# One core: an attention and mixture-of-experts layer, with TensorE's expert program as a loop and the planes copied inside SBUF

**Trace summary.** One profiled execution on the slowest core, in us unless ns is written; L12 is line 12 of the kernel. 1 busy time (PEld: TensorE's weight loads), 2 busy tenths in 40 slices (PEclk: granted clock), 3 DMA queues, 4 the chain that ended last, 5 costly groups with the idle time before them and its releaser, 6 DMA issues.

```text
span 827.0 us, 22038 instructions
## 1 busy us (share of the span) xinstructions
PE 716.2 (87%) x7190; PEld 482.7 (58%) x7190; DVE 547.6 (66%) x1478; ACT 425.8 (51%) x933; POOL 475.8 (58%) x599
## 2 busy tenths in 40 slices
PE   0368888888888988778999999999999999999995
PEld 0234555555555655445787776778767555555553
DVE  5466887878686868744666654545555577777776
ACT  2246776767576756553666554545545233333331
POOL 3568688677767653786333332223323677777774
PEclk9778999999999999998999999999999999999998
DMA  9565668576766665645777667575754344444433
GB/s 259 166 195 147 214 174 237 167 240 180 217 176 194 200 196 134 205 140 114 189 185 181 164 147 160 147 167 154 173 141 121 90 148 144 136 141 143 138 110 114
DMA packets 146942, 137.45 MB, mean 166 GB/s; under 512 B 70496, under 2 KB 126560, under 8 KB 146848
## 3 DMA queue, kind: packets, MB, share of 16 engines
q1 hardware_dynamic: 125104, 78.44, 35.6%
q0 software_dynamic: 20880, 57.44, 24.0%
q10 hardware_dynamic: 864, 0.28, 0.2%
HBM read 60.87 MB, written 60.82 MB: 147 GB/s over the span
## 4 chain that ended last, share of the span: by engine, by line
PE 31%; SPq 17%; POOL 17%; issue 13%; DMA 9%; DVE 8%; ACT 4%; ACTq 0%; POOLq 0%; DVEq 0%
POOL arena L642 16%; PE bank L1221 16%; SPq L458 10%; SPq L450 4%; PE bank L1381 3%; DMA arena<-arena 3%; DVE arena L1027 3%; DMA arena<-xs_d 2%; PE bank L1309 2%; PE bank L1332 2%; PE bank L1323 2%; DMA arena<-in_jrow 1%; ACT arena L704 1%; PE bank L1560 1%; SPq L455 1%
## 5 line engine op out<-in xcount | busy, mean ns | idle before, releaser
L1221 PE MATMUL bank<-whi,arena 128*128 (+1 forms) x1376 | 323.2, 293 | 16.2 <-ACT arena L710 7.4
L1221 PE MATMUL bank<-wlo,arena 128*128 (+1 forms) x688 | 201.2, 292 | 0.0
L632 POOL DMA_DIRECT2D y_d<-arena x144 | 77.8, 540 | 177.7 <-DVE arena L1152 97.0
L1221 PEld LDWEIGHTS bank<-whi,arena 128*128 128x128 f16 x1376 | 135.5, 98 | 61.6 <-ACT arena L710 9.6
L642 POOL DMA_INDIRECT arena<-y_d,slot x128 | 134.3, 1049 | 41.7 <-issue 38.7
L1027 DVE TENSOR_REDUCE arena<-bank 128x2 bf16<-128x512 f32 (+1 forms) x192 | 123.4, 684 | 52.4 <-PE bank L1332 47.2
L704 ACT ACTIVATE arena<-bank 128x512 f32<-128x512 f32 x192 | 104.4, 592 | 83.4 <-PE bank L1332 79.0
L1136 DVE SCALAR_TENSOR_TENSOR arena<-bank,arena 128x176 f32<-128x176 f32 x144 | 49.2, 341 | 116.9 <-ACT arena L800 116.0
L1221 PE MATMUL bank<-xhi,whi 128*128 128x512 f16 (+1 forms) x272 | 94.2, 346 | 3.1 <-DVE arena L1019 2.4
L1221 PE MATMUL bank<-xlo,whi 128*128 128x512 f16 (+1 forms) x272 | 94.1, 346 | 0.0
L1221 PE MATMUL bank<-xhi,wlo 128*128 128x512 f16 (+1 forms) x272 | 93.9, 345 | 0.0
(11 more groups left out here) (188 smaller groups left out, 1342.4 us busy)
## 6 DMA issues: line engine op xcount, KB each, us to landing
y_d<-arena POOLq DMA_DIRECT2D x144, 128.0 KB, 2.3
qk_d<-arena SPq DMA_DIRECT2D x96, 128.0 KB
arena<-qk_d SPq DMA_DIRECT2D x64, 192.0 KB
whi<-in_wall SPq DMA_DIRECT2D x8, 608.0 KB, 7.4
wlo<-in_wall SPq DMA_DIRECT2D x8, 608.0 KB
arena<-xs_d SPq DMA_DIRECT2D x35, 128.0 KB, 2.2
arena<-in_x SPq DMA_DIRECT2D x16, 256.0 KB
base_d<-arena SPq DMA_DIRECT2D x16, 256.0 KB
```

The source lines that it names most:

```text
L632: nc.gpsimd.dma_start(y_v[i * U + u], yb[:, u]).then_inc(ys_done[u], 16)
L1221: last = mm(dst, a, b, start=start and n == 0, stop=stop and n == 3 * len(pairs) - 1, **more)
```

**Timings so far.**

- time, median of 3 runs: 831.75 us (824.87 to 832.9)
- profiled execution: 828.74 us, span 827.0 us
- TensorE: 716.2 us busy, 87%
- VectorE: 547.6 us busy, 66%
- GpSimd: 475.8 us busy, 58%
- ScalarE: 425.8 us busy, 51%
- DMA queue q1: 125104 packets, 78.44 MB, 35.6% of 16 engines
- mean granted clock of TensorE: 0.962

**Computes.**

```python
xn = layernorm(x)                                   # x: 16 x 256 x 256, f32
# attention: 16 heads of 16, latent keys and values
c = xn @ w_dkv.T                                    # 128 wide
q, k, v = xn @ w_q.T, c @ w_uk.T, c @ w_uv.T
scores = q @ k.T * scale + alibi                    # causal
attn = softmax(scores) @ v @ w_o.T
# feed-forward on 4096 rows
top4 = top_k(softmax(xn @ gate_w.T), 4)             # 16 experts, weights made to sum to 1
sparse = sum_e combine[:, e] * ((silu(xn @ g_e.T) * (xn @ u_e.T)) @ d_e.T)     # inner width 176
shared = sigmoid(xn @ vec.T) * ((silu(xn @ G.T) * (xn @ U.T)) @ D.T)           # inner width 704
out = x + attn + shared + sparse
```

**Change tried.**

- SyncE copies each plane from SBUF to SBUF: twelve copies of 16 partitions for each batch in place of six to DRAM and four back. qk_d is gone; the heads' rows of w_q and w_uk are permuted on the host to fit. The copies of a batch are all issued ahead of its peaks.
- VectorE takes up `logits_out` and `places_out` between the two row maxima of superstep 5, `top_places` in superstep 0 and `top_masks` in superstep 3.
- The supersteps end one batch earlier. The outputs of batch 15 (turning them, normalising, turning them back, projecting) are laid between the four tiles of the experts' first round, in a bank of the row scores (BANK_N[1]); SyncE loads the first expert tiles one batch earlier in its program.
- TensorE's expert program is unrolled for the first three rounds and then a loop over the other 33, three rounds in a pass, with waits and expert columns from registers; a column row of `texp` is padded by four.

The core of the diff:

```diff
@@ -428,14 +427,13 @@
-            def planes_out(m, w, hl, planes, done):
-                for c, p in enumerate(planes):
-                    sp.dma_start(qk_d[m % 2, w, c].rearrange("d i e t -> i d (e t)"), hl[:, p]).then_inc(done, 16)
-            def planes_in(m, w, dst, landed):
-                for e in range(2):
-                    sp.dma_start(dst[64 * e:64 * e + 48, m % NBUF],
-                                 qk_d[m % 2, w, :, :, :, e].rearrange("c d i t -> (c d) i t")).then_inc(landed, 16)
+            def planes(m, hl, dst, part, cs, landed):
+                for c in cs:
+                    for e in range(2):
+                        at = 64 * e + HD * c
+                        sp.dma_start(dst[at:at + HD, m % NBUF],
+                                     hl[:, part, e * S:(e + 1) * S]).then_inc(landed, 16)
@@ -468,21 +466,18 @@
                 if m < B:
+                    if m >= NBUF:
+                        sp.wait_ge(t_ps, 12 * (m - NBUF) + 12)
                     sp.wait_ge(khi_done, m + 1)
+                    planes(m, khl, kT, 0, (0, 2), k_in)
                     sp.wait_ge(klo_done, m + 1)
-                    planes_out(m, 1, khl, (0, 1, 0), k_out)
+                    planes(m, khl, kT, 1, (1,), k_in)
                     sp.wait_ge(qhi_done, m + 1)
+                    planes(m, qhl, qT, 0, (0, 1), q_in)
                     sp.wait_ge(qlo_done, m + 1)
-                    planes_out(m, 0, qhl, (0, 0, 1), q_out)
+                    planes(m, qhl, qT, 1, (2,), q_in)
...
                     peaks_in(n, 0)
-                if m < B:
-                    if m >= NBUF:
-                        sp.wait_ge(t_ps, 12 * (m - NBUF) + 12)
-                    sp.wait_ge(k_out, 48 * m + 48)
-                    planes_in(m, 1, kT, k_in)
-                    sp.wait_ge(q_out, 48 * m + 48)
-                    planes_in(m, 0, qT, q_in)
@@ -490,9 +485,7 @@
                     expert_weights(n)
-                if n == 17:
-                    sp.wait_ge(t_ps, 12 * B)
-                    sp.wait_ge(v_done, B)
+                if n == B:
@@ -513,10 +506,14 @@
+            sp.wait_ge(t_ps, 12 * B)
...
                 shared_piece(i)
+                if i == 1:
+                    sp.wait_ge(base_done, B)
+                    sp.dma_start(base_d[B - 1].rearrange("p (t h) -> p t h", t=QT), base).then_inc(bs_done, 16)
@@ -718,13 +715,13 @@
                 if m >= 1:
-                    act.wait_ge(k_out, 48 * m)
+                    act.wait_ge(k_in, 96 * m)
...
                 if m >= 1:
-                    act.wait_ge(q_out, 48 * m)
+                    act.wait_ge(q_in, 96 * m)
@@ -816,7 +814,13 @@
             steps = (silu, inner_hi, rows_out)
-            expert_rounds(act, steps, shared_weights_hi, rows_kept)
+            def last_outputs(u):
+                if u == 2:
+                    outputs_hi(B - 1)
+            outputs_kept(B - 1, 1)
+            expert_rounds(act, steps, shared_weights_hi, rows_kept, last_outputs)
@@ -1086,6 +1091,11 @@
                         row_max(gu)
+                    if s == 5 and pos == 0:
+                        if n % 2 == 0 and 0 <= n // 2 + 1 < NG:
+                            logits_out(n // 2 + 1)
+                        if n % 2 and (n + 1) // 2 < NG:
+                            places_out((n + 1) // 2)
@@ -1099,8 +1109,6 @@
                         slots(n // 2)
-                    if s == 5 and 0 <= gp - 1 < NG:
-                        logits_out(gp - 1)
@@ -1108,12 +1116,9 @@
                             top_values(gp)
+                            top_places(gp)
                         if s == 3:
-                            top_places(gp)
-                        if s == 4:
                             top_masks(gp)
-                        if s == 5:
-                            places_out(gp)
@@ -1151,7 +1156,17 @@
-            expert_rounds(dve, (inner, inner_lo, rows_out), shared_weights_lo)
+            def last_outputs(u):
+                if u < 2:
+                    rows_out_of(B - 1, u)
+                elif u == 2:
+                    outputs_lo(B - 1)
+                else:
+                    base_rows(B - 1)
+            base_rows(B - 2)
+            expert_rounds(dve, (inner, inner_lo, rows_out), shared_weights_lo, None, last_outputs)
@@ -1300,8 +1315,8 @@
                 if u == 0:
-                    pe.wait_ge(k_in, 32 * n + 32)
-                    pe.wait_ge(q_in, 32 * n + 32)
+                    pe.wait_ge(k_in, 96 * n + 96)
+                    pe.wait_ge(q_in, 96 * n + 96)
@@ -1432,14 +1447,17 @@
                 pe.wait_ge(osb_done, 2 * n + 2)
+                if n == B - 1:
+                    pe.wait_ge(max_done, 12 * B)
...
                     pe.wait_ge(klo_done, n + 4)
-                elif n >= 1:
+                elif 1 <= n < B - 1:
                     pe.wait_ge(base_done, n)
+                dst = bank[BANK_X[1] if n < B - 1 else BANK_N[1]]
                 for b in range(4):
-                    last = nc.tensor.transpose(bank[BANK_X[1]][:, b * P:(b + 1) * P],
+                    last = nc.tensor.transpose(dst[:, b * P:(b + 1) * P],
@@ -1517,16 +1535,22 @@
-            pe.wait_ge(base_done, B)
+            def last_outputs(u):
+                if u < 2:
+                    outputs_turned(B - 1, u)
+                elif u == 2:
+                    outputs_back(B - 1)
+                else:
+                    projected(B - 1)
+            pe.wait_ge(base_done, B - 1)
...
             def experts(i, b):
-                pe.reg_load(offs[b], texp[0:1, i * U:(i + 1) * U])
+                pe.reg_load(offs[b], texp[0:1, bass.ds(i * U, U)])
@@ -1580,21 +1604,28 @@
                     n = i * U + u - k
-                    if k == 1 and u == 2 and i + 1 < last_round:
+                    if k == 1 and u == 2 and not (isinstance(i, int) and i >= last_round):
                         experts(i + 1, (b + 1) % BODY)
-                    if not 0 <= n < SLOT_TILES:
+                    if isinstance(i, int) and not 0 <= n < SLOT_TILES:
...
+            assert last_round % BODY == 0
             experts(0, 0)
-            for i in range(last_round):
+            for i in range(BODY):
                 for u in range(U):
-                    take(i, u, i % BODY)
+                    take(i, u, i)
+                    if i == 0:
+                        last_outputs(u)
+            with pe.Fori(1, last_round // BODY) as r:
+                for b in range(BODY):
+                    for u in range(U):
+                        take(r * BODY + b, u, b)
             for u in range(2):
-                take(last_round, u, last_round % BODY)
+                take(last_round, u, 0)
@@ -1669,7 +1700,7 @@
     def by_parity(w):
-        return w.reshape(HEADS // 2, 2, HD, -1).transpose(1, 0, 2, 3).reshape(H, -1)
+        return w.reshape(HEADS // 2, 2, HD, -1).transpose(1, 2, 0, 3).reshape(H, -1)
```

More of the change, by code:

```diff
@@ L106, in build @@
     base_d = nc.dram_tensor("base_d", (B, P, QT * H), F32, kind="Internal").ap()
-    qk_d = nc.dram_tensor("qk_d", (2, 2, 3, 16, 8, 2, S), F16, kind="Internal").ap()
     y_d = nc.dram_tensor("y_d", (SLOT_TILES * P, H), F32, kind="Internal").ap()
@@ L139, in build @@
         zslot = sb("zslot", [P, E], I32)
-        texp = sb("texp", [1, SLOT_TILES], I32)
+        texp = sb("texp", [1, SLOT_TILES + U], I32)
         trow = sb("trow", [1, SLOT_TILES], I32)
@@ L238, in build @@
         held = [view(at + i * PIECE, [PIECE])[0] for at in (1024, 1024 + CH, 7168) for i in range(CH // PIECE)]
-        a = 11280
+        a = 8704
         sg, a = view(a, [2, I])
@@ L306, in build @@
         qlo_done = sem("qlo_done")
-        k_out = sem("k_out")
-        q_out = sem("q_out")
         k_in = sem("k_in")
@@ L370, in supersteps, with expert_rounds @@
         def supersteps():
-            for g in range(-STEPS - 3, STEPS * (B + 2) + 1):
+            for g in range(-STEPS - 3, STEPS * (B + 1)):
                 yield g, g // STEPS, g % STEPS
-        def expert_rounds(eng, steps, between, rows=None):
+        def expert_rounds(eng, steps, between, rows=None, tail=None):
             last = SLOT_TILES // U
@@ L394, in expert_rounds @@
                         take(i, u, k)
+                    if i == 0:
+                        tail(u)
                 between(i)
@@ L459, in tile_in @@
                   .then_inc(xg_in[u], 16)
-            for n in range(-1, B + 3):
+            for n in range(-1, B + 2):
                 m = n + 1
@@ L750, in outputs_hi @@
                     act.wait_ge(wo_ps, n)
-                nc.scalar.activation(ohi.rearrange("p k t -> p (k t)"), bank[BANK_X[0]][:, :], ACT.Copy).then_inc(ohi_done, 1)
+                back = bank[BANK_X[0] if n < B - 1 else BANK_N[1]]
+                nc.scalar.activation(ohi.rearrange("p k t -> p (k t)"), back[:, :], ACT.Copy).then_inc(ohi_done, 1)
             for g, n, s in supersteps():
@@ L970, in tiles_out @@
                 dve.wait_ge(tl_ps, 1)
```

(17 more changed lines are left out.)

**After the run.** Change in run time: -3.3%.

The changed kernel takes 802.12 us (median of 10 runs, 800.16 to 803.39), the kernel before 830.39 us in the same session (10 runs, 824.63 to 837.63). The ratio is 0.9666, 95% interval 0.9634 to 0.9699: 28.3 us less. The runs also lie closer together: 3.2 us apart in place of 13.0.

A forecast was written before the change was run, and what follows sets the result against it. The prediction took TensorE to bound all three stages. From 831.75 us, attention -17, transition -5, experts +5 and shared stage unchanged gave 815 us, 8 times in 10 between 799 and 834.

The forecast's parts named there:

- Attention, forecast -17 us: Attention: dropping the planes' DRAM trip and routing earlier frees up to 24 us of TensorE waits; new waits leave -17.
- Transition, forecast -5 us: Attention to experts: last outputs between expert tiles start experts near 370, not 379.48, after GpSimd's last scatter; -5 us net.
- Experts, forecast +5 us: Expert stage, without slack: looping TensorE's program takes nothing away, adds eleven back edges and register arithmetic per wait; +5 us.
- half a microsecond: Experts: assumed cost of one loop back edge, read from ScalarE's idle times near 1 us across its loop edges.
- the way to 843 us: Experts, strongest counter-case: wait registers limit TensorE's sequencer, 0.25 us for each of 132 looped tiles, +33; no separate chance.

**Why the prediction stayed in its range, and where it was wrong.**

Forecast: 815 us, 799 to 834; measured: 802.12 us. Direction and range held, but the forecast gain was 17 us and the measured one 28.3, and the sum came that near by luck: the transition lost 5.4 us where 5 were to be gained, the experts gained 5.5 where 5 were to be lost, and the two errors cancel. The main causes of the measured 28.3 us are two. One is the new way of the planes, the stacked queries and keys that SyncE's queue brings for each batch: with the planes alone sent through DRAM again the kernel took 813.0 us, 10.9 more. The other is TensorE's looped expert program: unrolled again, the kernel took 812.19 us, 10.1 more. The routing order is worth at most some 2 us (804.32 us without it, within the scatter of the runs), the interleaved outputs nothing that can be measured (799.82 us without them, at the same ratio to the kernel before). That makes 23.2 us; the rest, some 5 us, no run assigns. Parts undone one at a time need not add up, since each may hide a wait of another; that is argued and not shown.

- **Attention, forecast -17 us from two waits of 15.3 and 8.5 us.** From first to last row score the traces show 17.6 us less, and another 4.5 us ahead of the first row score, which the forecast had left out. The size was right by luck, the split was not. With the planes alone through DRAM again the wait ahead of the row scores came back (17.3 us), but first to last row score grew by only 10.4 us. The 8.5 us ahead of the position matmuls, for VectorE's routing, were not on the path between them: in the old order 5.9 us of that wait came back, yet first to last row score took 292.6 us, against 295.2 with the new order. So some 7 of the 17.6 us are assigned by no run; the two parts were not undone together. What the routing order gains is at the start, where the first row score comes at 35.1 us and not at 40.4.
- **Why the planes gain: the short trip and the early place, only together.** The place is that in SyncE's program, where the planes of the next batch stand ahead of or behind the first peaks (the row maxima) of the running one. Copies inside SBUF behind the peaks took 854.25 us, the DRAM trip ahead of the peaks 855.0 us, the DRAM trip behind the peaks 813.0 us, and the copies ahead of the peaks 802.12 us. SyncE's queue issued its copies one behind the other, about 0.7 us each. Twelve copies behind the peaks (8.55 us of issuing) land too late for the next batch's row scores, which wait 47.8 us in all. Six writes and four reads ahead of the peaks make the peaks late, and the key scores wait 55.3 us: SyncE's queue stands 28.3 us for the writes to land, and 26.5 us for the low halves, which the copies need not wait for before the high halves go out. That these two waits are what makes the place dear for the DRAM trip is read from the trace; writes issued piece by piece, as the copies are, were not tried. The forecast saw the shorter trip and not the place.
- **Transition, forecast -5 us from laying the last outputs between expert tiles: wrong.** It gave nothing. The first expert matmul did come 28.6 us sooner, 5.3 us more than attention's end. But in the first round VectorE waits 5.32 us for GpSimd's slot move (30 short operations that work out the rows' places, behind its scatters), and TensorE 4.58 us for VectorE. From the last scatter to the end of that wait it is 24.0 us with the outputs interleaved and 24.0 us with them first. Between the end of attention and expert tile 12 the changed kernel even loses 5.4 us: attention's end had moved by 23.3 us, GpSimd's chain by only 18.2. With the shared weights' first pieces converted a round later, so that VectorE need not wait for the slot move, the kernel took 797.83 us, 4.3 us less. Even then the chain holds TensorE once more, for 3.43 us three tiles later, because GpSimd's first stores of expert rows stand behind the same slot move. The forecast named the last scatter (363.12 us before the change) as a condition, and missed the operations behind it.
- **Experts, forecast +5 us for the loop: the wrong sign, and the largest miss.** A pass of the loop takes 20.61 us, the shortest unrolled passes 20.58: beside them the back edge and the register waits show as 0.03 us a pass, not half a microsecond. That also answers the way to 843 us by 0.25 us for the registers of each tile, which would be 3 us a pass. The half microsecond had no ground: the idle times of ScalarE that it was read from (1.06 us, twice) are waits for TensorE and hold no price of an edge. Unrolled, TensorE's program is slower by 8.3 us in the experts and 2.5 us behind them; over eight middle passes it is 175.84 us against 164.89. In the trace 7.5 us are waits for tile loads between 400 and 600 us (0 looped), beside 17 instruction fetches of 16 KB on queue q8 (0 looped), and the slowest transposing load takes 6.2 us to land, not 4.3. The forecast took the experts of the kernel before for a stage almost without gaps, though its trace has 5.9 us of waits for tile loads between 382 and 630 us, and looked at what a loop adds but not at what the unrolled program costs.

That unrolling costs the time in the experts is shown. How, is only read from the traces. In the two unrolled kernels 14 of 17 stalls of small packets (over 0.6 us in place of 18 ns) begin within 2 us behind the start of a fetch; the nine kernels with the loop have no fetch in the same stretch and 0 to 3 stalls each, the longest of 1.06 us against 1.84. Around the fetch at 578.0 us TensorE stood 2.07 us, and its granted clock was 0.50 for 3 us behind that. Two probes did not settle it. An added copy of 16 KB in each round (800.68 us) travelled as 1 KB packets, and unrolling the other engines' programs (800.31 us) made no further fetch of 16 KB, only five packets of 8 KB on q14.

The 2.5 us of the shared stage do not all belong to the loop. From the last turn to the end the unrolled kernels took 189.0 us, with 16.1 us (14.6 in the kernel before) of VectorE's idle time for the gathers of y_d. Three looped kernels timed on the same chip as the unrolled one took 187.7 to 187.8 us, with 10.1 to 11.8 us of it; the changed kernel and five others, timed elsewhere, 186.4 to 186.5 us, with 2.8 to 3.4. So about half of the 2.5 us may go with the chip, and no run says why the rest goes with the loop.

Two statements of the Trainium skill bear on this. The page "Runtime: NRT & Kernel Launch", section "Instruction fetch mechanics", has the instruction memory refilled in blocks of 16 KiB, "mostly hidden", and warns that a taken branch out of the fetched window stalls, so that kernels prefer full unrolling. The 16 KB packets agree. No stall of that kind shows here: between 400 and 600 us TensorE's loop of three rounds has no packet on q8 and no wait over 0.2 us. The preference does not hold for this kernel, whose unrolled form is 10.1 us slower. The page "DMA: Bandwidth & Descriptors", section "Queues, rings and completion order", says that a DMA engine turns between its queues only at packet boundaries. Waiting behind the 1.62 us fetch on one engine does not explain the stall at 578.8 us: sixteen packets stood at once and all ended at 580.61 to 580.63, 1.0 us behind the end of the fetch.

**What to carry to other kernels.**

Before counting a wait as gain, ask what else holds that point: here 8.5 us of waits for VectorE's masks were worth at most some 2 us, and an earlier start of the experts nothing, because GpSimd's chain ended when it ended. Where one queue issues for several consumers, shortening one transfer and moving it forward are one decision: here either step alone made the kernel over 40 us slower than neither. A long unrolled program on the engine that bounds is not free; look for its instruction packets and for small scattered waits on loads, and try a loop.

**What the runs showed of the hardware.**

- A loop on TensorE with expert columns and wait values from registers ran at 20.61 us for twelve tiles, 20.58 unrolled at its best.
- Only TensorE's program changed the instruction packets on q8: 64 unrolled, 45 looped, and still 45 with the other engines' expert programs unrolled, which took q14 from 30 packets to 35.
- A copy of one contiguous 16 KB row in DRAM went out as 1 KB packets of 51 ns on average (400 to 600 us), an instruction packet of the same size as one packet of 1136 ns.
- Small packets on SyncE's queue, 18 ns as a rule, now and then stood together and ended together: sixteen of them at 580.61 to 580.63 us after up to 1.84 us, and thirteen in the looped kernel, with no fetch near, after up to 1.06 us.
- With its waits grown by some 50 us in attention, the mean granted clock of TensorE fell too: 0.937 with the copies behind the peaks, against 0.968. Behind one wait of 2.07 us in the experts it was 0.50 for 3 us.
